# A decoder layer on eight cores: masks and the shared gate spread by transposes, and the value-delta fold with its weights stationary in four column groups

## The edit

The fold now has the delta weights stationary, widened to 32 columns (GpSimd copies them into four new sets of `wgd_wide`), and Wv moves through, one head for each of the four column groups. VectorE copies the four partial rows out of PSUM, and a second small product (`gather_delta`) adds them and turns them. On TensorE the fold stands ahead of query 6 and the gather behind it; on VectorE `gather_rows` and `pick_rows` change places. The mask spreads and the spread of the shared gate use the transpose of a broadcast column, where a plain product of that column with the identity stood. The staging slot of Wv is free after the first of the two products.

```diff
--- before.py
+++ after.py
@@ -64,6 +64,7 @@
 LAST_LOW_POOL = {c: max([LOWS_POOL.index(x) + 1 for x in LOWS_POOL if x[0] == c], default=0) for c in SPLITS}
 GROUPS, WIDTH = 4, 32
 GATE_SETS = H + 2
+WIDE_SETS = GATE_SETS + HKV
 
 EARLY_SLOTS, RAW_SLOTS = 2, 7
 SLOT_ORDER = (2, 3, 4, 5, 6, 1, 0)
@@ -200,7 +201,7 @@
     small = again(po)
     s["cap"], s["wgd"] = small.sb("cap", [P, P]), small.sb("wgd", [P, H + HKV, HKV])
     s["x_whole"] = small.sb("x_whole", [P, KT, TOK])
-    s["wgd_wide"], s["gd_parts"], s["gather"] = small.sb("wgd_wide", [P, GATE_SETS, WIDTH]), small.sb("gd_parts", [P, TOK]), small.sb("gather", [P, 2 * HKV])
+    s["wgd_wide"], s["gd_parts"], s["gather"] = small.sb("wgd_wide", [P, WIDE_SETS, WIDTH]), small.sb("gd_parts", [P, TOK]), small.sb("gather", [P, 2 * HKV])
     for n in ("clamped", "gate_exp", "gate_exp1", "sig_raw", "sig", "bias", "keep", "keep_neg", "bias0", "madd"):
         s[n] = small.sb("m_" + n, [P, SEQS, HKV])
     s["ident"] = whole.sb("ident", [P, P])
@@ -222,7 +223,7 @@
 x_loaded x1_loaded first_half ident_loaded wgd_loaded cap_loaded gains_loaded consts_set gain_ready
 ln_stats ln_mv ln_var ln_rstd ln_xn
 w_hi w_lo_dve w_lo_pool job_done job_hi job_lo
-wide_zero wgd_wide vd_folded vd_ready x_whole_ready gather_ready parts_done parts_taken gd_done first_turned second_whole gate_clamped gate_exp_ready chain mask_spread mask_ready
+wide_zero wgd_wide vd_wide vd_parts_done vd_parts_taken vd_folded vd_ready x_whole_ready gather_ready parts_done parts_taken gd_done first_turned second_whole gate_clamped gate_exp_ready chain mask_spread mask_ready
 s_done logits_ready nmax_ready exp_ready rinv_ready probs_ready t_done pT_hi pT_lo pv_done oT_hi oT_lo wo_done x_added
 item_done squares_ready sums_ready item_var_ready item_rstd_ready normed_ready
 router_loaded router_hi router_lo
@@ -369,7 +370,7 @@
 
                     name, g = chunk
                     if name == "wvT":
-                        sp.wait_ge(sem["vd_folded"], 1)
+                        sp.wait_ge(sem["vd_parts_done"], 1)
                     elif chunk == ("wq", 0):
                         sp.wait_ge(sem["job_done"], JOB[("q", 1)] + 1)
                     elif name == "fold":
@@ -493,6 +494,7 @@
 
                     pool.wait_ge(sem["wgd_loaded"], 16)
                     pool.wait_ge(sem["wide_zero"], 1)
+                    nc.gpsimd.tensor_copy(s["wgd_wide"][:, GATE_SETS:WIDE_SETS, 0:HKV], s["wgd"][:, H:H + HKV, :]).then_inc(sem["vd_wide"], 1)
                     nc.gpsimd.tensor_copy(s["wgd_wide"][:, 0:H, 0:HKV], s["wgd"][:, 0:H, :]).then_inc(sem["wgd_wide"], 1)
 
                 nc.gpsimd.memset(s["neghalf"][:], -0.5).then_inc(sem["consts_set"], 1)
@@ -847,6 +849,11 @@
                     dve.wait_ge(sem["wide_zero"], 1)
                     nc.vector.tensor_copy(s["wgd_wide"][:, H:H + KT, HKV:2 * HKV], out_ps[:, 0:KT * HKV].rearrange("p (k n) -> p k n", k=KT)).then_inc(sem["vd_ready"], 1)
 
+                def take_delta_parts():
+
+                    dve.wait_ge(sem["vd_parts_done"], 1)
+                    nc.vector.tensor_copy(s["gd_parts"][:], out_ps[:, TOK:2 * TOK]).then_inc(sem["vd_parts_taken"], 1)
+
                 def take_parts():
 
                     dve.wait_ge(sem["parts_done"], 1)
@@ -887,7 +894,7 @@
                     nc.vector.tensor_tensor(s["madd"][:], s["bias0"][:], s["keep_neg"][:], ALU.add).then_inc(sem["chain"], 1)
 
                 stats(0), moments(0), stats(1), moments(1), rows(0), rows(1), second_rows(), job("rows1", 0), low("wq", 1), low("wq", 2), low("wq", 3)
-                pick_rows(), low("wk", 0), low("wv", 0), take_delta(), low("wo", 0), gather_rows(), low("wo", 1), take_parts(), low("wo", 2)
+                gather_rows(), low("wk", 0), take_delta_parts(), low("wv", 0), take_delta(), pick_rows(), low("wo", 0), low("wo", 1), take_parts(), low("wo", 2)
                 clamp_gates(), key_biases(), low("wo", 3), low("cwk", 0), low("ctx", 0), mask(0), row_max(0), job("v", 0), job("v", 1), mask(1)
                 invert(0), row_max(1), job("fold", 0), row_max(2), invert(1), sums(0), job("fold", 1), p_lo(0), row_max(3), key_gain(), job("fold", 2)
                 scale(0), o_lo(0), invert(2), p_lo(1), sums(1), job("fold", 3), row_max(4), o_lo(1), p_lo(2), invert(3), scale(1), job("fold", 4)
@@ -1019,12 +1026,20 @@
                 def fold_delta():
 
                     chunk_loaded(pe, ("wvT", 0))
-                    pe.wait_ge(sem["wgd_loaded"], 16)
+                    pe.wait_ge(sem["vd_wide"], 1)
                     wvT = stage(("wvT", 0)).rearrange("p (h n) -> p h n", h=HKV)
+                    for h in range(HKV):
+                        mm = nc.tensor.matmul(out_ps[h * WIDTH:(h + 1) * WIDTH, TOK:2 * TOK], s["wgd_wide"][:, GATE_SETS + h, :], wvT[:, h, :],
+                                              start=True, stop=True, skip_group_check=True, tile_position=(0, h * WIDTH))
+                    mm.then_inc(sem["vd_parts_done"], 1)
+
+                def gather_delta():
+
+                    pe.wait_ge(sem["vd_parts_taken"], 1)
+                    pe.wait_ge(sem["gather_ready"], 1)
                     for kt in range(KT):
-                        for h in range(HKV):
-                            mm = nc.tensor.matmul(out_ps[:, kt * HKV:(kt + 1) * HKV], wvT[:, h, kt * P:(kt + 1) * P], s["wgd"][:, H + h, :],
-                                                  start=(h == 0), stop=(h == HKV - 1), skip_group_check=True)
+                        mm = nc.tensor.matmul(out_ps[:, kt * HKV:(kt + 1) * HKV], s["gd_parts"][:, kt * P:(kt + 1) * P], s["gather"][:, 0:HKV],
+                                              start=True, stop=True, skip_group_check=True)
                     mm.then_inc(sem["vd_folded"], 1)
 
                 def fold(j):
@@ -1041,8 +1056,7 @@
 
                     pe.wait_ge(sem["chain"], 8)
                     for g in range(HKV):
-                        mm = nc.tensor.matmul([t_ps, o_ps][b][:, g * P:(g + 1) * P], s["madd"][:, b, g:g + 1].to_broadcast([P, P]), s["ident"][:],
-                                              start=True, stop=True, skip_group_check=True)
+                        mm = nc.tensor.transpose([t_ps, o_ps][b][:, g * P:(g + 1) * P], s["madd"][:, b, g:g + 1].to_broadcast([P, P]), s["ident"][:])
                     mm.then_inc(sem["mask_spread"], 1)
 
                 def scores(u):
@@ -1228,8 +1242,7 @@
                             mm = nc.tensor.matmul(share_ps[d % 2][:, pair_of(j)], s["rows_of"][:, first:first + 2, :].rearrange("p e i -> p (e i)"), s["combT"][:],
                                                   start=True, stop=True, skip_group_check=True)
                         else:
-                            mm = nc.tensor.matmul(up_ps[0][0:INNER, j * P:(j + 1) * P], s["gate_w"][:, j, :].to_broadcast([P, INNER]), s["ident"][:],
-                                                  start=True, stop=True, skip_group_check=True)
+                            mm = nc.tensor.transpose(up_ps[0][0:INNER, j * P:(j + 1) * P], s["gate_w"][:, j, :].to_broadcast([P, INNER]), s["ident"][:])
                     mm.then_inc(sem["share_ready"], 1)
 
                 def table():
@@ -1275,7 +1288,7 @@
                         nc.tensor.matmul(bank[:, 0:P], s["ident"][:], s["ident"][:], start=True, stop=True, skip_group_check=True)
 
                 warm_up(2), first_rows(0), first_rows(1), warm_up(1, P), whole_query(0), whole_query(1), query(2), query(3), query(4), query(5)
-                query(6), fold_delta(), query(7), gates_and_deltas(), key(0), gather(), key(1), value(0), spread_masks(0), scores(0), value(1)
+                fold_delta(), query(6), gather_delta(), query(7), gates_and_deltas(), key(0), gather(), key(1), value(0), spread_masks(0), scores(0), value(1)
                 scores(1), spread_masks(1), item(0), fold(0), scores(2), item(1), turn(0), fold(1), scores(3), scores(4), fold(2), values(0), turn(1)
                 scores(5), fold(3), output(0), values(1), turn_item(0), turn(2), item(2), fold(4), output(1), turn(3), fold(5), values(2), scores(6)
                 fold(6), output(2), values(3), turn(4), scores(7), turn_item(1), output(3), item(3), turn_item(2), values(4), turn(5), fold(7)
```

## What the kernel has to compute

```python
# block 1, x is normalised; Wv 256x512, Wd 512x4, Wg 2048x4, 4 key heads
q_flat, v_flat = x @ Wq, x @ Wv
gate, delta = q_flat @ Wg, v_flat @ Wd
bias = (sigmoid(gate) * delta).transpose(0, 2, 1)        # b, 4, s
logits = q @ k.T * scale + bias[:, :, None, None, :]      # bias is by key
allowed = causal & (bias > 0)[:, :, None, None, :]
p = softmax(where(allowed, logits, finfo.min))
# block 3
shared = dot(silu(dot(h, shared_gate_w.T)) * dot(h, shared_up_w.T), shared_down_w.T)
shared = sigmoid(dot(h, shared_expert_gate_w.T)) * shared  # one number for each token
```

## Baseline

| what | value |
|---|---|
| time, median of 3 runs | 211.15 us (210.81 to 211.57) |
| span of the profiled execution, slowest core (core 3) | 209.0 us |
| spans of the eight cores | 205.4 to 209.0 us |
| mean granted TensorE clock, each core | 0.998 to 1.000 |
| busy: TensorE, VectorE, ScalarE, GpSimd | 94%, 74%, 64%, 51% |
| chain that ended last | PE 76%, DVE 14%, DMA 3%, ACT 3% |

### Profiler output for the unedited kernel

How to read it: one execution, slowest core, us unless ns; L and a number is a source line. 1 busy time by engine, 2 the same in 40 slices (tenths; PEclk the granted TensorE clock), 3 DMA queues, 4 the chain that set the end, 5 groups by cost and what they waited for, 6 DMA issues and landing times.

```text
span 209.0 us, 4083 instructions; the slowest of 8 cores (205.4 to 209.0 us)
## 1 busy us (share of the span) xinstructions
PE 197.4 (94%) x1450; PEld 182.0 (87%) x1450; DVE 153.8 (74%) x294; ACT 133.8 (64%) x313; POOL 106.1 (51%) x97
## 2 busy tenths in 40 slices
PE   3599998999999899999999999899999999999994
PEld 2389987888999688888989999899999999999993
DVE  2233679999998875888888867667876687888661
ACT  2246669797888767679999664377666456654520
POOL 2046323287247367564747430955666475677200
PEclk9999999999999999999999999999999999999999
DMA  5999892954320000440002179625899999210001
GB/s 74 320 311 318 269 323 76 295 165 137 89 78 0 0 3 0 139 177 3 2 2 79 75 252 323 238 98 142 195 265 382 224 261 205 55 34 19 2 3 50
DMA packets 11221, 29.68 MB, mean 142 GB/s; under 512 B 1280, under 2 KB 5568, under 8 KB 11200
## 3 DMA queue, kind: packets, MB, share of 16 engines
q1 hardware_dynamic: 10912, 29.21, 47.4%
q10 hardware_dynamic: 288, 0.20, 0.4%
HBM read 29.08 MB, written 0.33 MB: 141 GB/s over the span
## 4 chain that ended last, share of the span: by engine, by line
PE 76%; DVE 14%; DMA 3%; ACT 3%; issue 1%; POOL 0%; ACTq 0%; DVEq 0%
PE bank L117 19%; PE bank L119 19%; PE bank L118 19%; PE bank L1063 4%; DMA s_ident<-ident 3%; PE bank L1147 3%; PE bank L982 3%; PE bank L1077 3%; DVE s_woL L695 2%; ACT s_probs L552 2%; DVE s_nmax L729 1%; PE bank L1036 1%; DVE s_sums L759 1%; PE bank L1275 1%; DVE s_item_var L761 1%
## 5 line engine op out<-in xcount | busy, mean ns | idle before, releaser
L461 POOL TENSOR_TENSOR s_probs<-s_probs,s_rinv 128x512 f32<-128x512 f32 (+1 forms) x17 | 16.8, 990 | 24.6 <-DVE s_rinv L733 24.6
L467 POOL TENSOR_TENSOR s_item_rstd<-s_item_var,s_neghalf 128x4 f32<-128x4 f32 x16 | 16.1, 1008 | 11.7 <-DVE s_item_var L761 11.4
L620 ACT ACTIVATE s_silu<-bank 128x512 f32<-128x512 f32 x16 | 9.4, 595 | 18.9 <-PE bank L119 18.9
L117 PE MATMUL bank<-s_wdnH,s_innerL 128*128 128x256 f32 x64 | 18.2, 285 | 0.0
L118 PE MATMUL bank<-s_wdnL,s_innerH 128*128 128x256 f32 x64 | 18.1, 283 | 0.0
L119 PE MATMUL bank<-s_wdnH,s_innerH 128*128 128x256 f32 x64 | 18.1, 283 | 0.0
L815 DVE TENSOR_TENSOR s_act<-bank,s_silu 128x512 f32<-128x512 f32 x16 | 11.0, 688 | 9.1 <-PE bank L119 9.1
L827 DVE TENSOR_TENSOR bank<-s_act,s_shares 128x512 f32<-128x512 f32 x13 | 16.5, 1279 | 0.0
L808 DVE TENSOR_TENSOR s_wdnL<-s_raw,s_wdnH 128x512 fp32r<-128x512 f32 x16 | 13.6, 852 | 1.1 <-ACT s_wdnH L598 1.1
L477 POOL TENSOR_TENSOR s_wgu3L<-s_raw,s_wgu3H 128x512 fp32r<-128x512 f32 x8 | 11.1, 1410 | 6.6 <-ACT s_wgu3H L591 6.6
L529 ACT ACTIVATE s_q<-bank 128x512 f32<-128x512 f32 x16 | 9.6, 598 | 7.2 <-PE bank L119 3.4
(11 more groups left out here) (255 smaller groups left out, 771.3 us busy)
## 6 DMA issues: line engine op xcount, KB each, us to landing
s_raw<-experts SPq DMA_DIRECT2D x16, 768.0 KB, 9.0
s_stage<-attn SPq DMA_DIRECT2D x16, 512.0 KB, 8.0
s_stage<-fold SPq DMA_DIRECT2D x8, 384.0 KB, 3.7
s_shares<-weight_table SPq DMA_DIRECT2D x8, 384.0 KB, 8.7
s_stage<-attn SPq DMA_DIRECT2D x2, 256.0 KB, 6.7
s_stage<-ctx SPq DMA_DIRECT2D x1, 256.0 KB, 3.6
s_raw<-shared SPq DMA_DIRECT2D x1, 256.0 KB, 6.7
s_shares<-weight_table SPq DMA_DIRECT2D x2, 128.0 KB, 2.9
```

The lines of the kernel that those rows point to most:

```text
L117: nc.tensor.matmul(out, ll, rh, start=start, stop=False, skip_group_check=True)
L461: nc.gpsimd.tensor_tensor(probs, probs, unit_slot("rinv", u)[:, heads_of(i)].unsqueeze(2).to_broadcast(list(probs.shape)), ALU.mult).then_ ...
L467: nc.gpsimd.tensor_tensor(item_slot("item_rstd", r), item_slot("item_var", r), s["neghalf"][:], ALU.pow).then_inc(sem["item_rstd_ready"], 1)
```

## A guess before measuring

TensorE was taken to bound the changed stage up to 26 us, then nearly all VectorE from 27.5 to about 50 us. Savings of 0.6 + 0.1 + 0.3 = 1.0 us took 211.15 to 210.1 us, 8 times in 10 between 209.4 and 211.2.

## On the chip

Faster: a run takes 0.55% less time than it did.

| | before | after |
|---|---|---|
| time, median of 6 runs each | 211.14 us (210.81 to 211.57) | 210.11 us (209.43 to 210.66) |
| ratio after to before | | 0.9945, 95% interval 0.9919 to 0.9972 |
| span of the profiled execution | 209.0 us (core 3) | 208.9 us (core 7) |
| spans of the eight cores | 205.4 to 209.0 us | 205.3 to 208.9 us |
| mean granted TensorE clock | 0.998 to 1.000 | 0.998 to 1.000 |

The account below looks back on a forecast made before the run.

Parts of the forecast that it names:

- The fold: Value-delta fold ahead of query 7 on TensorE: shorter passes save about 0.65 us, counted as 0.6 us.
- The wait for the copy: At the fold's gather on TensorE: it may wait some 0.1 us for VectorE's new 0.42 us copy.
- main way to a slower kernel: VectorE 1.5 us late for the gather, or moved pick delaying wo's split: 211.9 us; slower by over 0.3% had chance 0.07.
- The chain behind passes it on whole: Behind query 7: the chain of waits should pass on the fold's 0.6 us whole.
- The masks: Two mask spreads: transposes save 0.6 us twice on TensorE, but where VectorE leads, so 0.1 us counted.
- The shared gate: Near the end, where TensorE alone is the limit: two transposes replace four passes of 0.58 us, saving 0.3 us.

## Review

### Why the prediction was right, and where its terms were off

**The main cause.** The kernel is faster by 1.03 us (ratio 0.9945, interval 0.9919 to 0.9972) because the fold in its new form and place lets TensorE reach the end of query 7 0.60 us earlier, and because the spread of the shared gate near the end, made by transposes, takes TensorE 0.54 us less together with the products next to it. Measured from each core's first product of query 2, the copy of query 7 starts after 10.19 us in place of 10.79 us. With the old fold and all spreads as transposes it starts after 10.80 us, and the whole kernel takes 0.9992 of the time of before (0.9960 to 1.0025). In that run the stretch from the gate's spread to the last write of x keeps its gain, 7.10 us in place of 7.57. With the shared gate's spread alone put back to plain products, that stretch is 7.57 us again, and 0.07 us come back in the stretch ahead of it. The two gains sum to 1.14 us. The time alone carries only the sum: the 95% intervals of the single runs are about 0.4% to 0.65% wide, more than either part.

**The fold: 0.6 us forecast, 0.60 measured, by other terms than forecast.** The prediction took 8 passes in column groups at about 0.5 us and a gather of about 0.5 us, against 1.68 us, a saving of 0.65 us, less 0.1 us of waiting. The chain shows 0.57 and 0.34 us, a saving of 0.77 us. The gather's 0.5 us had been read from a row of the timeline, whose end on TensorE is modelled and reaches past the next start. Against that stands a term that the prediction did not have: the first product behind the new fold held the chain for 0.31 us in place of 0.12 us, which takes 0.19 us back. That the sum still came out at 0.6 us is in part luck.

**Why the new form is cheaper.** In the old form each of the 16 passes moved only 4 columns, yet took 1.68 / 16 = 0.105 us, with 128 columns of weights to load, and the records of its loads fill 1.88 us. Those of the new fold's 8 loads of 32 columns take 0.16 us. This fits old passes that go at the pace of their loads, though no run changed the width of the weights alone. The Trainium skill, "TensorE: Matmul & The Clock Gate", in the section "LDWEIGHTS (loading the stationary operand)", says that a load costs by its columns, P / 1.2 in ns. For 128 columns that is 107 ns (an estimate from the page's formula), and the spacing of 105 ns agrees with it. The new form moves 256 columns past 32 columns of weights. Full-width products that move 256 columns, both operands f32, held the chain for 0.86 us for four passes elsewhere in this kernel. Eight one after the other would then be 1.72 us (an estimate that no run tried), no better than the old fold. Eight in four column groups held it for 0.57 us. The Trainium skill, "TensorEngine Tiling (Array Packing)", in "When to Use Tiling", names this very move for a right-hand side of up to 32 columns, stationary and streaming operands swapped and column tiling of four. The trace bears it out, by 1.68 us against 0.57 us.

**The wait for the copy: about 0.1 us forecast, none measured.** The prediction feared that the gather would wait for VectorE's copy of the parts. The copy ended 0.22 us before the gather started, as query 6 lay between. The gain needs that order: with the new fold moved behind query 6, TensorE waited 0.55 us for the copy, the gather held the chain for 0.61 us in place of 0.34 us, and the copy of query 7 started after 10.83 us, so the whole gain was gone. The prediction's main way to a slower kernel, a VectorE 1.5 us late or a row pick that pushes wo's split back, did not come: the pick took 0.21 us, and VectorE had 0.77 us of idle time left ahead of the next split.

**The chain behind passes it on whole: held, by the medians.** From the copy of query 7 to the end of the bias chain it is 7.16 us in both kernels, and from there to the split of the first attention output 16.03 and 16.05 us. One core of the changed kernel differed, with 7.87 and 14.95 us, for a reason that no run shows.

**The masks: 0.1 us forecast, nothing measured.** The prediction expected two savings of 0.6 us on TensorE, nearly all in VectorE's shadow. The savings were 0.43 and 0.45 us (0.89 to 0.46 us and 0.81 to 0.36 us, from start to start). The forecast had set the 1.05 us of a merged row, whose modelled end reaches past the next start, against 0.44 us of the chain, which counts from end to end. With plain products put back in the masks alone, the median of every stretch stayed within 0.02 us of the changed kernel's. TensorE waits there for VectorE, and its idle time behind the second spread took the saving: 0.72 us ahead of the next product. The shadow is thin, though: in one core of eight with the plain products, VectorE waited 0.19 us for the second spread.

**The shared gate: 0.3 us forecast, 0.54 measured.** This is the term that was mis-sized. The prediction took 0.58 us for the four passes and about 0.25 us for two transposes, both by the chain, and the chain of the changed kernel shows 0.22 us for the two. So their price was nearly right. What the sum lacked is the product behind the spread, which held the chain for 0.32 us behind the plain passes and for 0.12 us behind the transposes, 0.20 us less. From start to start the same saving looks different: 0.58 to 0.13 us for the spread, and 0.20 to 0.12 us for the gap ahead of it. With the plain passes put back alone, 0.54 us came back.

**The sum.** 0.6 + 0.1 + 0.3 = 1.0 us was forecast. By the stretches it was 0.60 + 0.00 + 0.54 = 1.14 us, and by the medians of the times 1.03 us. The masks were a little too high and the gate too low, so two misses partly cancelled, and within the fold's term two more did. The right total owes something to luck; the two places of the gain and the overlap at the masks were foreseen. The 0.1 us between stretches and times is inside the measurement's uncertainty.

### What to carry to other kernels

A product that moves only a few columns past many columns of weights can be priced by its weight loads: here 0.105 us for each pass of 4 columns past 128. Swapping the operands paid here with column groups side by side (0.57 us for 8 passes), and by the estimate above it would not have paid without them. The small result then needs a copy (0.42 us on VectorE) and a gather (0.34 us), and the copy must be covered by other work. Price the neighbours of a block too: the first product behind it gave back 0.19 us at the fold and saved 0.20 us at the shared gate. A saving counts only where its engine leads: the same change from product to transpose gave 0.54 us at the end, where TensorE alone set the pace, and nothing that the medians show at the masks, where VectorE did. Where cores start at different times, compare stretches from a common event on each core; the spans of two slowest cores can hide a gain as large as this one.

### What the runs showed of the hardware that was not expected

- The product behind a block on TensorE can carry a part of the block's price. By the chain, one that otherwise takes 0.12 us took 0.31 us behind the fold in column groups, 0.22 us behind the old fold or a gather, 0.32 us behind the plain spread of the shared gate, and 0.12 us behind the same spread by transposes.
- A spread with 128 columns of weights costs per pass about the same in either form: 0.89 us for eight plain passes, 0.46 us for four transposes, so the transpose gains by having half the passes. With 64 columns of weights four plain passes took 0.58 us, 0.145 us each. Its two transposes took 0.22 us by the chain, 0.11 us each, and 0.13 us from start to start, so whether the narrower weights make a transpose cheaper stays open.
- Two runs of the same row pick cost very differently: in after it took 0.21 us, in before a row of 1.31 us while GpSimd was busy with a split of wq. Both times VectorE stood idle before its next step on the path began, for 0.95 us in before and 0.77 us in after.
- In some cores the stretch of 150 us was longer by up to 1.0 us. It took 150.96 to 151.08 us in five cores: one with the masks put back, two with the shared gate put back, two with the spreads alone. In each of the five VectorE waited 1.4 or 2.0 us for the table of expert weights that it reads back. In one of them (core 3 of the kernel with the shared gate put back), the waits between 140 and 170 us have this row (engine, line, waited for: us, times, longest):

```profile
DVE bank L829 <- DMA s_shares<-weight_table: 2.0, 1, 2.0
```

TensorE was busy for 29.31 of 30 us there, where a core without the wait was busy for all 30. No core of the changed kernel's profiled execution was hit. The event is not tied to the change by any run here, but it shows how near that read is to setting the end. One core of before took 150.66 us without that wait.
